# The row of value products between a turn's halves, exponentials two tiles ahead, and another split of the copies

## What was changed

TensorE: the value products stand between the low and the high half of the turn of every fourth tile, not after both. ScalarE: exponentials are two tiles ahead (`LEAD`), and stand between the low and the high copy. Copies: ScalarE makes all low ones and the high ones of tiles 2 and 6 of eight (before: 2, 3, 6 and 7), VectorE the other six high ones. The semaphores of the copies are counted by half and engine.

```diff
@@ -38,7 +38,9 @@
 INVERT_AT = 3
 DIVIDE_AT = 2
 TRAIL = 3
-SCALAR_COPIES = (2, 3, 6, 7)
+SCALAR_LOWS = (0, 1, 2, 3, 4, 5, 6, 7)
+SCALAR_HIGHS = (2, 6)
+LEAD = 2
 FIRST_BIAS = 2
 AHEAD = 3
 T_BANKS = 3
@@ -430,7 +432,9 @@
         low_turned = m.sem("low_turned")
         high_turned = m.sem("high_turned")
         low_copied = m.sem("low_copied")
+        low_copied_s = m.sem("low_copied_s")
         high_copied = m.sem("high_copied")
+        high_copied_s = m.sem("high_copied_s")
         pv_done = m.sem("pv_done")
         inverted = m.sem("inverted")
         inverse_turned = m.sem("inverse_turned")
@@ -456,19 +460,18 @@
         BLOCKS = P // HD
 
 
-        scalar_high = [sum(t % CT in SCALAR_COPIES for t in range(n)) for n in range(CT + 1)]
-
-        def highs_by_scalar(n):
-            return n // CT * scalar_high[CT] + scalar_high[n % CT]
-
-        def wait_high(eng, n):
-
-            if highs_by_scalar(n):
-                eng.wait_ge(high_copied_s, highs_by_scalar(n))
-            if n - highs_by_scalar(n):
-                eng.wait_ge(high_copied, n - highs_by_scalar(n))
-
-        high_copied_s = m.sem("high_copied_s")
+        scalar_copies = (SCALAR_LOWS, SCALAR_HIGHS)
+
+        def by_scalar(half, n):
+            return n // CT * len(scalar_copies[half]) + sum(t < n % CT for t in scalar_copies[half])
+
+        def wait_copied(eng, half, n):
+
+            of_scalar = by_scalar(half, n)
+            if of_scalar:
+                eng.wait_ge((low_copied_s, high_copied_s)[half], of_scalar)
+            if n - of_scalar:
+                eng.wait_ge((low_copied, high_copied)[half], n - of_scalar)
 
         def copy(engine_copy, n, half):
             t = n % TILES
@@ -586,6 +589,8 @@
         def _(act):
             def exp(n):
                 t = n % TILES
+                if n >= 2 * CT and n % CT == 0:
+                    act.wait_ge(inverted, n // CT - 1)
                 act.wait_ge(negated, n + 1)
                 nc.scalar.activation(rows[:, n % 4], rows[:, n % 4], ACT.Exp, bias=neg_max[:, n // TILES % 2, t:t + 1], scale=-1.0,
                                      accum_out=row_sums[:, n // CT % 2, n // QT % HG, n % QT:n % QT + 1]).then_inc(exp_done, 1)
@@ -594,20 +599,25 @@
                 for q in range(FIRST_BIAS):
                     act.wait_ge(adj_loaded[q], 16)
                     nc.scalar.activation(mask[:, q], bias[:, 0, q], ACT.Relu).then_inc(first_positive, 1)
-            exp(0)
+            def copy_half(n, half):
+                if n % CT in scalar_copies[half]:
+
+                    if n // CT >= 2:
+                        act.wait_ge(pv_done, n // CT - 1)
+                    if half == 0:
+                        act.wait_ge(low_turned, n + 1)
+                        copy(nc.scalar.copy, n, 0).then_inc(low_copied_s, 1)
+                    else:
+                        act.wait_ge(high_turned, n + 1)
+                        copy(nc.scalar.copy, n, 1).then_inc(high_copied_s, 1)
+
+            for n in range(LEAD):
+                exp(n)
             for n in range(LAST):
-                cc = n // CT
-                if n + 1 < LAST:
-                    if n + 1 >= 2 * CT and (n + 1) % CT == 0:
-                        act.wait_ge(inverted, (n + 1) // CT - 1)
-                    exp(n + 1)
-                if n % CT == 0 and cc >= 2:
-                    act.wait_ge(pv_done, cc - 1)
-                act.wait_ge(low_turned, n + 1)
-                copy(nc.scalar.copy, n, 0).then_inc(low_copied, 1)
-                if n % CT in SCALAR_COPIES:
-                    act.wait_ge(high_turned, n + 1)
-                    copy(nc.scalar.copy, n, 1).then_inc(high_copied_s, 1)
+                copy_half(n, 0)
+                if n + LEAD < LAST:
+                    exp(n + LEAD)
+                copy_half(n, 1)
 
         @block.vector
         def _(dve):
@@ -638,12 +648,16 @@
                     dve.wait_ge(out_stored[d % 2], 16 * (d // 2))
                 nc.vector.tensor_tensor(out_t[:, d % 2], o_ps[:, 0:CHUNK], divisor[:, d % 2], ALU.mult).then_inc(out_ready, 1)
 
-            def copy_high(n):
-                if n % CT not in SCALAR_COPIES:
-                    if n % CT < 3 and n // CT >= 2:
+            def copy_half(n, half):
+                if n % CT not in scalar_copies[half]:
+                    if n // CT >= 2:
                         dve.wait_ge(pv_done, n // CT - 1)
-                    dve.wait_ge(high_turned, n + 1)
-                    copy(nc.vector.tensor_copy, n, 1).then_inc(high_copied, 1)
+                    if half == 0:
+                        dve.wait_ge(low_turned, n + 1)
+                        copy(nc.vector.tensor_copy, n, 0).then_inc(low_copied, 1)
+                    else:
+                        dve.wait_ge(high_turned, n + 1)
+                        copy(nc.vector.tensor_copy, n, 1).then_inc(high_copied, 1)
 
             def flag(r):
                 dve.wait_ge(negated, (r + 1) * TILES)
@@ -665,7 +679,8 @@
                 if x < LAST:
                     negate(x)
                 if x >= TRAIL:
-                    copy_high(x - TRAIL)
+                    copy_half(x - TRAIL, 0)
+                    copy_half(x - TRAIL, 1)
                 cc = x // CT
                 if x % CT == INVERT_AT and cc:
                     invert(cc - 1)
@@ -693,23 +708,24 @@
                                             k_st[:, j, half * HALF:(half + 1) * HALF], start=True, stop=True)
                 last.then_inc(scored, 1)
 
-            def turn(n):
-                pe.wait_ge(exp_done, n + 1)
-                for half, turned in ((0, low_turned), (1, high_turned)):
-
-                    if n >= 2 and half == 0:
-                        wait_high(pe, n - 1)
-                    if n and half == 1:
-                        pe.wait_ge(low_copied, n)
-                    for k in range(NT // 2):
-                        last = nc.tensor.transpose(t_ps[:, (2 * n + half) % T_BANKS, k * P:(k + 1) * P], rows[:, n % 4, half * HALF + k * P:half * HALF + (k + 1) * P], ident[:])
-                    last.then_inc(turned, 1)
+            def turn(n, half):
+                if half == 0:
+                    pe.wait_ge(exp_done, n + 1)
+
+                if n >= 2 and half == 0:
+                    wait_copied(pe, 1, n - 1)
+                if n and half == 1:
+                    wait_copied(pe, 0, n)
+                for k in range(NT // 2):
+                    last = nc.tensor.transpose(t_ps[:, (2 * n + half) % T_BANKS, k * P:(k + 1) * P],
+                                               rows[:, n % 4, half * HALF + k * P:half * HALF + (k + 1) * P], ident[:])
+                last.then_inc((low_turned, high_turned)[half], 1)
 
             def values(d, kt):
                 r = d // CHUNKS
                 if kt == 0:
-                    pe.wait_ge(low_copied, (d + 1) * CT)
-                    wait_high(pe, (d + 1) * CT)
+                    wait_copied(pe, 0, (d + 1) * CT)
+                    wait_copied(pe, 1, (d + 1) * CT)
                     if d:
                         pe.wait_ge(out_ready, d)
                     if d % CHUNKS == 0:
@@ -727,10 +743,11 @@
                 cc, kt = n // CT, n % CT
                 if n + AHEAD < LAST:
                     score(n + AHEAD)
-                turn(n)
+                turn(n, 0)
                 if cc and kt % V_BATCH == V_BATCH - 1:
                     for k in range(kt - V_BATCH + 1, kt + 1):
                         values(cc - 1, k)
+                turn(n, 1)
             for kt in range(NT):
                 values(LAST_CHUNK - 1, kt)
```

## The program it belongs to

```python
# layer 0
scores = einsum('bhqd,bhkd->bhqk', q, k) / sqrt(32) + beta * adj
scores = where(adj > 0, scores, -9e15)
out = einsum('bhqk,bhkd->bhqd', softmax(scores), v)
# layer 1
a = einsum('bnhd,bmhd->bhnm', q, k) * 384 ** -0.5 + adj
o = einsum('bhnm,bmhd->bnhd', softmax(a), v)
y = x + o @ Wo.T + bo
```

## The kernel as it stood

| | |
|---|---|
| median of three runs | 3929.39 us (3927.14 to 3932.1) |
| the profiled execution, its own time | 3926.35 us |
| its span in the profile | 3924.8 us |
| TensorE matmuls busy | 3735.8 us (95%) |
| TensorE weight loads busy | 2906.7 us (74%) |
| ScalarE busy | 3134.9 us (80%) |
| VectorE busy | 2943.1 us (75%) |
| GpSimd busy | 714.7 us (18%) |
| copies of a half, ScalarE | 2304 of 0.593 us |
| copies of a half, VectorE | 768 of 0.687 us |
| mean granted clock of TensorE | 0.981 |

### Profiler output for the unedited kernel

The page is one execution under the profiler, slowest core; times in us unless marked ns, Lnnn a source line. Parts: engine busy times, 40 slices in busy tenths (PEclk is TensorE's granted clock), DMA queues, the critical chain, the costliest instruction groups (busy, mean ns, idle before and its releaser), DMA issues. The chain is left out here.

```text
span 3924.8 us, 85051 instructions
## 1 busy us (share of the span) xinstructions
PE 3735.8 (95%) x31752; PEld 2906.7 (74%) x31752; DVE 2943.1 (75%) x5554; ACT 3134.9 (80%) x5776; POOL 714.7 (18%) x291
## 2 busy tenths in 40 slices
PE   7997799999999999999699979999999999999968
PEld 6886677777777777777488867777777777777758
DVE  5665688888888888888466668888888888888855
ACT  3233799999999999999222269999999999999941
POOL 0000662534435261600000000000000000000015
PEclk9998899999999999999799999999999999999989
DMA  5566334443525344342577754434344344352438
GB/s 194 228 239 222 119 106 123 110 129 96 152 78 153 90 141 110 115 109 68 194 283 275 275 178 142 108 118 137 109 137 110 115 110 144 86 154 77 105 118 288
DMA packets 261887, 573.49 MB, mean 146 GB/s; under 512 B 58961, under 2 KB 140785, under 8 KB 261521
## 3 DMA queue, kind: packets, MB, share of 16 engines
q1 hardware_dynamic: 248354, 513.52, 42.0%
q0 software_dynamic: 13168, 55.05, 4.2%
HBM read 391.40 MB, written 176.96 MB: 145 GB/s over the span
## 5 line engine op out<-in xcount | busy, mean ns | idle before, releaser
L625 DVE CUSTOM_DVE_ANT_0 rows_attend<-s_ps_attend,bias_attend 128x1024 f32<-128x1024 f32 x1536 | 1838.7, 1215 | 374.6 <-PE s_ps_attend L692 348.0
L590 ACT ACTIVATE rows_attend<-rows_attend,neg_max_attend 128x1024 f32<-128x1024 f32 x1536 | 1793.6, 1168 | 27.7 <-DVE neg_max_attend L625 27.7
L705 PE MATMUL t_ps_attend<-ident_attend,rows_attend 128*128 128x128 f32 x12288 | 1621.0, 275 | 3.4 <-ACT rows_attend L590 3.2
L705 PEld LDWEIGHTS t_ps_attend<-ident_attend,rows_attend 128*128 128x128 f32 x12288 | 1408.4, 141 | 290.6 <-ACT rows_attend L590 122.1
L476 ACT COPY probs_attend<-t_ps_attend 128x512 f32<-128x512 f32 x2304 | 1272.3, 593 | 43.3 <-PE t_ps_attend L705 24.1
L692 PE MATMUL s_ps_attend<-k_st_attend,q_st_attend 128*128 128x512 f32 x3072 | 1107.2, 442 | 67.7 <-DMA k_st_attend<-k_parts 38.8
L718 PE MATMUL o_ps_attend<-probs_attend,v_attend 128*32 128x256 f32 x12288 | 742.2, 382 | 1.3 <-DVE out_t_attend L639 1.3
L692 PEld LDWEIGHTS s_ps_attend<-k_st_attend,q_st_attend 128*128 128x128 f32 x3072 | 464.8, 191 | 249.5 <-issue 156.6
L718 PEld LDWEIGHTS o_ps_attend<-probs_attend,v_attend 128*32 128x32 f32 x12288 | 361.0, 109 | 263.3 <-issue 65.9
L476 DVE COPY probs_attend<-t_ps_attend 128x512 f32<-128x512 f32 x768 | 527.2, 687 | 2.4 <-PE t_ps_attend L705 2.1
L360 PE MATMUL unit_ps_project<-h_t_project,w_parts_project 128*128 128x512 f32 x1728 | 423.4, 400 | 0.0
(11 more groups left out here) (46 smaller groups left out, 1437.3 us busy)
## 6 DMA issues: line engine op xcount, KB each, us to landing
q_st_attend<-q_parts SPq DMA_DIRECT2D x768, 128.0 KB, 2.7
k_st_attend<-k_parts SPq DMA_DIRECT2D x768, 128.0 KB, 3.2
bias_attend<-in_adj SPq DMA_DIRECT2D x128, 512.0 KB, 7.3
q_parts<-parts_project SPq DMA_DIRECT2D x48, 1024.0 KB, 3.9
k_parts<-parts_project SPq DMA_DIRECT2D x48, 1024.0 KB, 3.9
x_project<-in_x POOLq DMA_DIRECT2D x18, 1536.0 KB, 7.8
v_rows<-v_out_project SPq DMA_DIRECT2D x32, 768.0 KB, 4.5
v_attend<-v_rows SPq DMA_DIRECT2D x48, 512.0 KB, 3.5
```

The source lines that it names most:

```text
L590: nc.scalar.activation(rows[:, n % 4], rows[:, n % 4], ACT.Exp, bias=neg_max[:, n // TILES % 2, t:t + 1], scale=-1.0, accum_out=row_sums[: ...
L625: nc.vector.tensor_tensor_reduce(out=rows[:, n % 4], in0=s_ps[:, n % 2], in1=bias[:, b % 2, q], scale=-1.0, scalar=BIG, op0=ALU.add, op1=A ...
L705: last = nc.tensor.transpose(t_ps[:, (2 * n + half) % T_BANKS, k * P:(k + 1) * P], rows[:, n % 4, half * HALF + k * P:half * HALF + (k + 1 ...
```

## Forecast, written ahead of the run

The prediction took TensorE as the limit at 1.82 us a tile, 1.85 with small stalls; 0.055 us saved times 1536 tiles is 84 us, giving 3845 us, range 3785 to 3915 us.

## Measured

The kernel now needs 2.2% more time.

The changed kernel takes 4015.32 us (median of four runs, 4012.29 to 4017.47) against 3930.74 us for the kernel before in the same comparison. The ratio is 1.0216, with a 95% interval of 1.0198 to 1.0233: 84.6 us slower.

The account below looks back on a forecast made before the run.

Parts of the forecast that it names:

- ScalarE's work falls to 13.84 us in eight tiles: Attention stages, ScalarE: two two-copy and six one-copy exponentials per eight tiles take 13.84 us, 1.73 a tile, against 14.8 before.
- TensorE is then the limit, and the time falls towards 1.82 us a tile: Attention stages: TensorE needs about 7.3 us per four tiles, 1.82 each, against 7.62 before; without stalls, 131 us less.
- VectorE can use up the hole; stalls of about 0.1 us in four tiles: High half 1.9 us later every fourth tile; VectorE, 6.9 us busy per four, barely absorbs it; stalls about 0.1 us.
- The way to slower: VectorE waits 1.5 us per four tiles at the late high half: 2.1 us a tile, near 4230 us; slower, chance 0.14.
- Exponentials two tiles ahead take the turn's wait for them away: TensorE spends some 0.3 us per four tiles waiting; exponentials two tiles ahead should take most of that away.

## Afterwards

### Why the prediction was wrong

The prediction was 3845 us, faster with a chance of 0.80; the kernel took 4015.32 us, 2.2% more than before.

**The main cause.** The value products, 1.86 us of TensorE, now stand ahead of the high half of the turn. The high half of every fourth tile comes that much later, VectorE has its copy next in its order, and waits 1.05 us for it; the division, the negations and the reciprocal queue up behind. The distance between groups of value products grew from 15.21 to 15.68 us per eight tiles. With the value products behind both halves again, and everything else of the change kept, the kernel took 3934.38 us (ratio to before 1.001, interval 1.000 to 1.0019): their place costs 81 of the 84.6 us. With the late copies on ScalarE in place of two others, the number of copies on each engine unchanged, it took 3911.03 us.

The time is lost in every second group of four tiles, the one in which VectorE also divides the value products and inverts the row sums. There a ring, a chain through the engines that comes back to its start one period later, runs from the value products to a negation, through VectorE's order to the end of a copy, to the low half of the turn that needs the bank so emptied, and to the next value products. Here are the medians of the undisturbed intervals in both attention stages, in us; a row can differ from its sum by 0.01.

| kernel | products to negation | to the end of the copy | to the low half | to the next products | spacing |
|---|---|---|---|---|---|
| before | 2.63 | 3.91 | 0.12 | 1.02 | 7.68 |
| changed | 3.57 | 3.90 | 0.12 | 0.59 | 8.17 |
| changed, products behind both halves | 2.63 | 3.91 | 0.12 | 1.02 | 7.68 |
| changed, late copies on ScalarE | 3.02 | 3.91 | 0.12 | 0.59 | 7.63 |
| changed, reciprocal two tiles later | 3.57 | 3.57 | 0.12 | 0.59 | 7.84 |

The change takes 0.43 us out of the ring, since only the low half of the turn is left ahead of the value products, and puts 0.94 us in: the late copy (0.61 us) and the division (0.33 us) now stand between the late half and the negation. With the value products behind both halves the same copy and the same division run within VectorE's waits.

**ScalarE's work falls to 13.84 us in eight tiles.** This held: its busy time fell by 190 us, from 3134.9 to 2945.2 us.

**TensorE is then the limit, and the time falls towards 1.82 us a tile.** This failed. ScalarE was busy for nearly the whole stage before, and I took that for what set the pace. In the kernel with the value products put back ScalarE has the same 190 us less to do (2944.9 us busy), and the time doesn't move. The work saved turned into waits of ScalarE for turned halves: 24.1 us over the run before, 236.7 us there. In the four tiles with the division the ring through VectorE has none of the work saved in it and stays at 7.68 us, so ScalarE was not what set the pace there even before, though by little: its exponential ended 0.19 us before the turn, where 0.05 us is the least seen. In the other four the spacing goes from 7.53 to 7.58 us, with the turn 0.05 us behind the end of its exponential in both kernels. With exponentials three tiles ahead and the late copies on ScalarE it took 3919.97 us, 1.90 us a tile and not 1.82.

**VectorE can use up the hole; stalls of about 0.1 us in four tiles.** This step failed, and it made the sign wrong. I compared sums of work, 6.9 us against 7.3 us, and the sum did fit: VectorE is as busy in the two kernels that are not slower (3174.4 and 3169.9 us) as in the changed one (3154.8 us). What counted is where its wait stands. Before, it waited for scores after the value products (348.0 us over the run) and for the products that it divides (199.0 us), with its copies done. After, it waits 411.0 us for a turned half, and the copy and the division come after the wait, ahead of the negations and of the copy that TensorE's next low half waits for. Moving the reciprocal and the transpose, 0.36 us, out of that stretch took 0.33 us off the slow spacing (8.17 to 7.84 us). The kernel took 3983.31 us, 32 us less than the changed one; 0.33 us in 192 chunks would be 63 us, and where the rest went stays open.

The Trainium skill, "PSUM — Partial Sum Buffer", section "Engine vs sequencer instructions", says that the queues of ScalarE and VectorE are strict FIFO. The trace agrees: the division starts 2.00 us after the start of its value products in the kernel before, and in the changed one, behind the late copy, 3.24 us after it.

**The way to slower.** I named the mechanism, VectorE waiting at the late high half, and gave it 4230 us, and slower as a whole a chance of 0.14. It waits 1.05 us, not 1.5, and I added the wait to VectorE's work as if it had had no other. It replaces those for scores and for value products, so 0.24 us per four tiles is lost on average, 0.49 us where VectorE divides and none in the other four.

**Exponentials two tiles ahead take the turn's wait for them away.** This failed too: weight loads of turns waited 122.1 us for an exponential before and 121.9 us after. Where VectorE divides, the lead did arrive at the last turn ahead of the value products: its exponential had ended 0.19 us before it in the kernel before and 0.72 us in the changed one. But in both that turn starts 0.12 us after VectorE's copy, so there was nothing to gain. In the other four tiles the exponential still ends only 0.06 us before it.

The value products moved alone, with the old order of ScalarE and the old copies, took 4126.09 us (ratio 1.0494): there ScalarE itself meets the late half. So the other two parts of the change give back 111 us of a 195 us loss, and give nothing where there is no such loss.

The Trainium skill, "Perfetto Trace Analysis", section "Identifying the Most-Contended Engine", says to optimise the engine with the highest occupancy first. Before, that was ScalarE (80%, against 75% for VectorE and 74% for TensorE's weight loads). Here the measurement decides otherwise: with ScalarE's busy time down by 190 us and the value products in their old place, the time changed by 0.1%.

### What to carry to other kernels

When an instruction block is moved ahead of another on one engine, list which engine consumes the later result, and what stands behind that consumer in its order: a wait costs what the work behind it holds up, not what the engine has left in its sum. Before counting on work saved on a nearly full engine, add up the rings through all engines with the waits between them; if one is as long as the present period, the saving becomes idle time. If a late result can't be avoided, give it to an engine that has other work ahead of it to fill the hole: with the late high copies on ScalarE, behind an exponential, the wait was 0.16 us and not 1.05. And do not take a profile's name for what ended a wait as final where the code waits for several things: compare the start with the end of each.

### What the runs showed of the hardware that was not expected

The low half of the turn ahead of the value products needs its exponential, and the bank of PSUM that VectorE's copy of the high half two tiles before it empties. Where VectorE divides, it starts 0.12 us (median) after the end of that copy in all the kernels of the table above, and also with exponentials three tiles ahead, while the exponential had ended 0.19 us before it in three of them and 0.39, 0.72 and 1.51 us in the others. The profile puts the pause before it, 0.30 or 0.37 us in most, down to "issue" in the changed kernel and to the exponential in the kernel before. From the end of an exponential that came last it is 0.05 us to the turn.

TensorE's weight loads also pause 0.17 us before the value products and 0.41 us behind them. The matmuls show no hole there: those of the value products are recorded from 1008.45 to 1010.38 us in the changed kernel, and the transposes behind them from 1010.32.
